# Macaron block on one core: pieces of the first two batches, the last batch and the tail put in another order, with eleven filler transposes

### What does this kernel compute?

```python
# x: (8, 512, 128) float32: 8 batches, 512 tokens, width 128; 16 heads of 64
def linear_attention(x, Wq, Wk, Wv, Wo):
    Q, K = phi(x @ Wq), phi(x @ Wk)              # phi(z) = elu(z) + 1, per head
    V = x @ Wv
    S, z = cumsum(K V^T over tokens), cumsum(K)  # causal
    out = (Q S) / max(Q z, 1e-6)
    return out @ Wo

def attn_block(x):
    x = x + linear_attention(layernorm(x, ln1_g, ln1_b), Wq, Wk, Wv, Wo)
    return x + gelu(layernorm(x, ln2_g, ln2_b) @ Wf1) @ Wf2     # Wf1: 128 x 512

def sign_ffn(x, w):
    return x @ sign(w).T

x = x + 0.5 * sign_ffn(layernorm(x), w)          # w: 128 x 128
x = x + attn_block(layernorm(x))
x = x + 0.5 * sign_ffn(layernorm(x), w)
```

### What does the change do?

In turns 0, 1 and 7 the q projection of pair 2 is issued ahead of turning k (already so in pair 0 of turns 0 and 1); in turn 0, eleven transposes whose result nobody reads follow it. ScalarE takes the exp of that q first too. In the same pairs the passes of the output projection go ahead of the k projection. In turns 0 and 1 the turning of the next batch's input goes from pair 6 to 7; in the others it stays in pair 6 but ahead of turning outputs. On ScalarE and VectorE, normalisations and high and low halves of weights move to other pairs. In the tail, VectorE makes the output rows ahead of the low half of the MLP's input, and TensorE puts one of two chunks of the late down projection between the turnings of the two halves.

```diff
+        def q_first(turn, p):
+
+            return (p == 0 and turn.late is None) or (p == 1 and (turn.front is None or turn.attn == 1))
...
 # TensorE
+                elif p == 7 and turn.front is not None and turn.late is None:
+                    turn_rows(turn, "xn_T", "ln1", turn.front)
...
-                elif p == 6 and turn.front is not None:
-                    turn_rows(turn, "xn_T", "ln1", turn.front)
+
+            def keep_busy(n, bank=None):
+
+                for _ in range(n):
+                    pe.transpose((av[1] if bank is None else bank)[:, 0:P], ident, ident)
...
-                    if scores_first:
+                    if q_first(turn, p):
                         project_q(b, p + 1)
+                    if b == 0 and p == 1:
+                        keep_busy(11, mx)
                     if p + 1 < NP:
                         turn_k(b, p + 1)
                     if not sign_first:
                         slot_a(turn, p)
-                    if p + 1 < NP and not scores_first:
+                    if p + 1 < NP and not q_first(turn, p):
                         project_q(b, p + 1)
+                    if q_first(turn, p):
+                        slot_of_passes(turn, p)
                     if p + 2 < NP and not scores_first:
                         project_k(b, p + 2)
-                    slot_of_passes(turn, p)
+                    if not q_first(turn, p):
+                        slot_of_passes(turn, p)
+                    if p == 6 and turn.front is not None and turn.late is not None:
+                        turn_rows(turn, "xn_T", "ln1", turn.front)
                     if p >= 2:
                         turn_out(b, p - 2)
...
             for g in range(2):
                 pe.wait_ge(rows_set["ln2"], (B - 1) * NC + (g + 1) * NH)
                 turned_half((ks[:], av[0])[g], tail_rows["ln2"], g).then_inc(tail_ln2_turned, 1)
-            late_down(2)
-            late_down(3)
+                late_down(2 + g)
...
 # ScalarE
+                    if p == 7 and a is not None and not late:
+                        attention_input(turn)
+                    if q_first(turn, p):
+                        exp_q(b, p + 1)
                     if p + 1 < NP:
                         copy_k_rows(b, p + 1)
+                    if p + 1 < NP and not q_first(turn, p):
                         exp_q(b, p + 1)
...
+                    if p == 6 and a is not None and late:
+                        attention_input(turn)
                     if p >= 2:
                         copy_out(b, p - 2)
...
-                    if p == 6 and a is not None:
-                        attention_input(turn)
...
-                    if p == 3 and b == 0:
+                    if p == 1 and b == 0:
+                        act.wait_ge(back_w_loaded, 16 * 3)
                         act.activation(wo_hi[:], wo_raw[:], ACT.Copy).then_inc(wo_hi_set, 1)
...
-                    if p == 2 and b == 0:
-                        act.wait_ge(back_w_loaded, 16 * 3)
+                    if p == 3 and b == 0:
                         act.activation(wf1_hi[:], wf1_raw, ACT.Copy).then_inc(wf1_hi_set, 1)
...
 # VectorE
-                    elif p == 5 and b == 0:
-                        normalise("ln1", a + 2, x1_all[:, a % KEPT, :], rows["ln1"])
...
-                    if p + 1 < NP:
-                        phi(b, p + 1, "q")
+                    if p == 7 and a is not None and late is None:
+                        low_half(turn)
                     mask_first = p == 0 and late is None
                     if mask_first:
                         mask(b, p)
+                    if p + 1 < NP:
+                        phi(b, p + 1, "q")
+                    if p == 1 and b == 0:
+                        normalise("ffn1", a + 2, x_rows, rows["ffn1"])
                     if p + 2 < NP:
                         phi(b, p + 2, "k")
...
-                    if p == 4 and b == 0:
+                    if p == 2 and b == 0:
                         dve.wait_ge(wo_hi_set, 1)
                         dve.tensor_tensor(wo_lo[:], wo_raw[:], wo_hi[:].bitcast(F32), ALU.subtract) \
                             .then_inc(wo_lo_set, 1)
-                    elif p == 4 and b == 1:
+                    elif p == 2 and b == 1:
                         dve.wait_ge(wf1_hi_set, 1)
                         dve.tensor_tensor(wf1_lo[:], wf1_raw, wf1_hi[:].bitcast(F32), ALU.subtract) \
                             .then_inc(wf1_lo_set, 1)
...
-                    elif p == 1 and b == 0:
-                        normalise("ffn1", a + 2, x_rows, rows["ffn1"])
...
-                    elif p == 2 and b == 0:
+                    elif p == 1 and b == 0:
                         normalise("in", b + 2, x1_all[:, b % KEPT, :], y0_all[:, b % KEPT, :])
...
-                    elif p == 3 and a is not None:
+                    elif p == (3 if b > 0 else 4) and a is not None:
                         normalise("ln1", a + 2, x1_all[:, a % KEPT, :], rows["ln1"])
...
-                    elif p == 6 and a is not None:
+                    elif p == 6 and a is not None and late is not None:
                         low_half(turn)
...
-            mlp_low_half(tail)
+            dve.wait_ge(u_hi_set, B - 1)
+            dve.tensor_scalar(uT[:], mx[:], gb[:, 2:3], gb[:, 3:4], ALU.mult, ALU.add).then_inc(mx_drained, 1)
             normalise_out(B - 1, NP - 1)
+            dve.wait_ge(mx_drained, tail.mx("mlp_T"))
+            dve.tensor_tensor(u_lo[:], uT[:], u_hi[:].bitcast(F32), ALU.subtract).then_inc(u_lo_set, 1)
```

More of the change, by code:

```diff
@@ L795, in sign_ffn_half @@
                 return last
-            def keep_busy(n):
-                for _ in range(n):
-                    pe.transpose(av[1][:, 0:P], ident, ident)
             keep_busy(6)
```

### What does the profiler show before the change?

The page is one execution under the profiler, slowest core; times in us unless marked ns, Lnnn a source line. Parts: engine busy times, 40 slices in busy tenths (PEclk is TensorE's granted clock), DMA queues, the critical chain, the costliest instruction groups (busy, mean ns, idle before and its releaser), DMA issues.

```text
span 521.3 us, 19242 instructions
## 1 busy us (share of the span) xinstructions
PE 501.8 (96%) x8294; PEld 418.0 (80%) x8294; DVE 393.8 (76%) x1041; ACT 328.0 (63%) x655; POOL 157.3 (30%) x177
## 2 busy tenths in 40 slices
PE   5989899999999999999999999999999999999996
PEld 4668777878888878888888888888888887788876
DVE  5769787787688876897778986788768885678754
ACT  4657666667556676567656775567755667567452
POOL 5014321243033430533305322143403342033322
PEclk9989999999999999999999999999999999999999
DMA  7000000000000000001000010000100000000001
GB/s 227 21 3 23 3 2 23 3 3 3 2 23 3 13 12 17 9 3 23 1 21 3 3 23 1 23 3 4 23 1 3 3 19 5 3 3 3 23 1 40
DMA packets 11906, 8.10 MB, mean 16 GB/s; under 512 B 1456, under 2 KB 11312, under 8 KB 11824
## 3 DMA queue, kind: packets, MB, share of 16 engines
q1 hardware_dynamic: 10992, 6.49, 4.6%
q10 hardware_dynamic: 832, 0.39, 0.3%
HBM read 4.79 MB, written 2.10 MB: 13 GB/s over the span
## 4 chain that ended last, share of the span: by engine, by line
PE 74%; ACT 13%; DVE 7%; issue 3%; POOL 1%; DMA 0%; DVEq 0%; ACTq 0%
PE pr_k L515 8%; PE pr_q L515 7%; PE scs L664 7%; PE avs L701 5%; PE pr_k L628 5%; PE avs L682 5%; PE mx L498 4%; PE ks L645 4%; PE mx L467 3%; PE ks L621 3%; PE mx L452 3%; PE mx L468 3%; PE mx L469 2%; PE scs L515 2%; PE avs L515 2%
## 5 line engine op out<-in xcount | busy, mean ns | idle before, releaser
L372 POOL TENSOR_TENSOR oT_lo<-oT,oT_hi 128x512 fp32r<-128x512 f32 x63 | 81.0, 1286 | 153.9 <-ACT oT L1010 153.9
L1182 DVE TENSOR_TENSOR probs<-scs,causal 128x1024 f32<-128x1024 f32 x64 | 78.1, 1220 | 10.4 <-PE scs L664 9.7
L1167 DVE SCALAR_TENSOR_TENSOR kT<-e_k,r_k 128x512 f32<-128x512 f32 x64 | 44.1, 690 | 27.3 <-ACT r_k L978 27.2
L1167 DVE SCALAR_TENSOR_TENSOR qT<-e_q,r_q 128x512 f32<-128x512 f32 x64 | 44.6, 697 | 23.9 <-ACT r_q L985 23.5
L984 ACT ACTIVATE e_q<-pr_q 128x512 f32<-128x512 f32 x64 | 38.3, 599 | 35.0 <-PE pr_q L515 35.0
L664 PE MATMUL scs<-qT,kT 64*64 64x128 f32 (+1 forms) x2048 | 54.8, 245 | 0.0
L996 ACT ACTIVATE k_rows<-pr_k 128x384 f32<-128x384 f32 x64 | 31.4, 491 | 31.1 <-PE pr_k L628 31.1
L664 PEld LDWEIGHTS scs<-qT,kT 64*64 64x64 f32 x2048 | 48.9, 134 | 1.5 <-issue 1.5
L1195 DVE SCALAR_TENSOR_TENSOR o_rows<-rden,avs 128x256 f32<-128x256 f32 x128 | 48.1, 417 | 2.2
L977 ACT ACTIVATE e_k<-pr_k 128x512 f32<-128x512 f32 x64 | 38.6, 603 | 17.0 <-PE pr_k L515 16.9
L701 PE MATMUL avs<-v_aug,probs 128*64 128x65 f32 x1024 | 43.9, 228 | 0.0
(11 more groups left out here) (239 smaller groups left out, 1239.9 us busy)
## 6 DMA issues: line engine op xcount, KB each, us to landing
x_in<-in_L_attn_x SPq DMA_DIRECT2D x15, 64.0 KB, 2.4
x_in<-in_L_attn_x SPq DMA_DIRECT2D x7, 128.0 KB, 2.1
out<-x SPq DMA_DIRECT2D x7, 128.0 KB, 1.9
out<-x SPq DMA_DIRECT2D x14, 64.0 KB, 2.1
w_raw<-in_L_attn_Wv SPq DMA_DIRECT2D x1, 512.0 KB, 4.2
w_raw<-in_L_attn_Wk SPq DMA_DIRECT2D x1, 512.0 KB, 4.9
w_raw<-in_L_attn_Wq SPq DMA_DIRECT2D x1, 512.0 KB, 5.8
wo_raw<-in_L_attn_Wo SPq DMA_DIRECT2D x1, 512.0 KB, 6.6
```

Source lines behind the costliest of these rows:

```text
L372: pool.tensor_tensor(oT_lo[:, p, :], oT[:, p % 2, :], oT_hi[:, p, :].bitcast(F32), ALU.subtract) \
L1167: dve.scalar_tensor_tensor(to[:, p % 3, :], e[:], 1.0, r[:], ALU.min, ALU.add).then_inc(phi_set, 1)
L1182: dve.tensor_tensor(probs[:, p % 2, :, :, :].rearrange("p e (n m) t -> p (e n) (m t)", m=2), scs[:].rearrange("p e (n m) -> p (e n) m", n= ...
```

### What were the times without the change?

| | |
|---|---|
| device time, median of 3 | 523.59 us |
| the profiled execution's own time | 523.05 us |
| its span in the trace | 521.3 us |
| PE busy | 501.8 us (96%) |
| DVE busy | 393.8 us (76%) |
| ACT busy | 328.0 us (63%) |
| POOL busy | 157.3 us (30%) |
| chain that ended last, by engine | PE 74%, ACT 13%, DVE 7%, issue 3% |
| three passes of one projection (q or k) at the full clock, in the chain | 0.70 us |
| four 128x128 transposes on PE, in the chain | 0.44 us |
| mean granted clock of TensorE | 0.994 |

### What was predicted before the run?

The prediction took TensorE to bound the kernel almost everywhere. Gains in turn 0, turn 1, turn 7 and the tail, 2.6 + 0.8 + 0.7 + 0.7 = 4.8 us, gave 518.8 us, range 516.2 to 521.6 us.

### Did it help?

Change in run time: -0.77%.

The changed kernel took 519.39 us (median of 4 runs, 519.16 to 519.68) against 523.47 us of the kernel before in the same session (4 runs, 523.13 to 523.87): ratio 0.9923, 95% interval 0.9912 to 0.9935. It is 4.1 us faster, by 0.8%.

A forecast was written before the change was run, and what follows sets the result against it.

The forecast's parts named there:

- TensorE bounds the kernel, only idle time and clock can be won.: Steady turns: TensorE busy 99.72 of 100 us; only idle time and clock in turns 0, 1, 7 and tail can be won.
- In turn 0 the moved projection and the fillers fill the wait of 1.8 us, which keeps the clock up: 0.7 + 1.7 = 2.4 us.: Start of pair 1: projection (0.70 us) and eleven fillers (1.2 us) fill the wait for phi; 2.4 us won with clock.
- Turn 0 in all: 2.6 us.: All of turn 0: 2.6 us won, including some VectorE waits removed by spreading normalisations and weight halves over other pairs.
- Turn 1: 0.8 us.: Between 110 and 120 us, turned input and its low half leave pair 6; 0.8 of 1.2 us idle won.
- Turn 7: 0.7 us.: The early q projection fills 0.7 us of the remaining wait for k.
- The tail: 0.7 us.: Early output rows win a 0.3 us wait, down projection between halves most of a 0.6 us wait: 0.7 us together.
- The steady turns stay as they are.: In the steady turns, TensorE busy 99.72 of 100 us, no gain was expected.
- The way to slower that was named: VectorE's earlier pieces delay phi and mask, clock falls twice, 3 us lost: 525 us; chance of slower by over 0.2% 0.05.

### Why was the prediction right, and where its steps were not?

The forecast was 518.8 us, within 516.2 to 521.6 us; measured were 519.39 us, against 523.47 before. The direction and the sum held, but the sum was right by luck: its steps missed by up to 1.05 us each way, and the errors cancelled.

The main cause of the gain is TensorE's waits in three places, and no one of them stands for the whole. In the tail, other work now stands where TensorE waited for normalised rows and output rows: with the tail's two edits undone the kernel took 1.26 us more. In turns 2 to 6, a bank of PSUM (the memory that TensorE writes to) comes free earlier and a short wait for output rows is covered: with turning the input put back behind the outputs in pair 6 it took 1.14 us more. In turn 0, TensorE's clock no longer falls: the kernel before took 0.9 us more in the 13 of its 22 runs with the lower mean clock, and the changed one without fillers had none such in 9. Some 1.1 us more are small waits in turns 0, 1 and 7, read from the two traces. Without the clock that is 3.5 us, and against those runs of before that kept their clock the changed kernel without fillers is faster by 3.5 and 3.4 us. With it the sum is 4.4 us where the result's medians show 4.1; the clocks of the four runs of before in that session are not on record, and the start of the first scores, which the change doesn't touch, alone differs by up to 0.9 us between executions.

- **TensorE bounds the kernel, only idle time and clock can be won.** Right: its busy time was 501.8 us before and 502.7 after, with eleven matmuls more.
- **In turn 0 the moved projection and the fillers fill the wait of 1.8 us, which keeps the clock up: 0.7 + 1.7 = 2.4 us.** Wrong in three ways. First, a misread condition: `q_first` for pair 1 holds for turns 1 and 7 alone, so in turn 0 no projection was moved there (the change's description says so of turn 0 too, and is wrong in that), and its 0.7 us never existed. Second, the clock was over-sized: from turning k to the scores of pair 1 the kernel took 3.92 us at the low clock and 2.54 us at the full one, 1.38 us, and of the 1.31 us won from the scores of pair 0 up to those 0.39 were given back by pair 4, at waits for phi of k (0.30) and for the states (0.33) in place of one for normalised rows (0.31): 0.92 us net. The forecast took all of the 1.7 us that the clock lacked in the windows as won, but TensorE's pieces did not take twice as long at half the clock: three passes of the q projection took 1.28 against 0.71 us. Third, the fillers were named as what keeps the clock up. They can do it: added alone to the kernel before they gave 522.51 us and no mean clock below 0.998 in 10 runs. They are not needed here: without them the changed kernel took 519.11 and 519.44 us in two sessions, with the mean clock at 0.999 or more in 9 of 9 runs. The reordering alone splits the 1.8 us of idle time into 0.4 and 1.4 us; whether it is this split that keeps the clock up stays open.
- **Turn 0 in all: 2.6 us.** From the scores of pair 0 to those of pair 7 it was 1.56 us (1.31 - 0.39 + 0.64). Spreading VectorE's pieces helped less than it seems: with the low halves of two weights put back to pair 4 the kernel took 519.55 us against 519.44, since a wait removed at one pair came back at the next.
- **Turn 1: 0.8 us.** 0.25 us. Moving the turned input from pair 6 to 7 won 0.44 us, its own length, as it fills a wait for output rows; two waits for output rows of 0.29 and 0.26 us stayed, and the new order in pair 1 cost 0.14 us: the wait for phi of k there (0.32 us) is gone, but the output projection, now ahead of the k projection, waits 0.27 us for VectorE.
- **Turn 7: 0.7 us.** The q projection of pair 2, moved ahead of turning k, does fill the wait (0.86 us in the trace of the kernel before), but ScalarE now makes exp of that q ahead of its copy of turned k, and the k projection waits 0.34 us for that copy. 0.25 us were left.
- **The tail: 0.7 us.** Mechanism right, size too small: 1.26 us. The waits in the profile's list (0.3 and 0.6 us) are counted from modelled ends (two transposes are shown with 0.38 us where the next piece starts 0.22 us after them); from start to start the gaps that closed were 0.4 and 0.8 us.
- **The steady turns stay as they are.** The step that failed most: they won 0.21 us in each of five turns, 1.05 us in the trace. They showed 99.72 of 100 us busy, and that was taken for "nothing to win". Of the 0.21 us some 0.13 are the sign layer's in pair 7: it writes the bank mx, which ScalarE freed late (at 239.05 us in turn 3 of the kernel before, 0.05 us ahead of the sign layer's start). Another 0.10 us are at the turning of output rows in pair 6, and 0.02 us are lost elsewhere.

On the clock, one and the same kernel had the lower mean clock or not, 13 of 22, with 0.9 us between. The forecast, made from one profile, took this for a fixed cost. The Trainium skill ("TensorE: Matmul & The Clock Gate", "Part 1: The HAM clock gate") says of the slow matmuls at a kernel's start that their number is "run-variable". These runs show such a variation for a fall in mid-kernel.

The way to slower that was named, VectorE's pieces ahead of phi delaying it until the clock falls again, shows in its first half only: with the normalisation of 1.0 us ahead of phi of k TensorE waits 0.30 us for that phi in turn 0, in place of 0.31 us for the normalised rows themselves in the kernel before, and the clock stays at 1.00.

### What carries over to other kernels?

Where the busiest engine is at 99.7%, still look at start-to-start distances of one repeated unit and at the bank or buffer that each piece needs: 0.2 us that no wait list shows, times five turns, was a quarter of this gain. Before a filler is put into a wait, see in several runs how often the clock falls there, and whether moved work alone stops it; here eleven transposes won nothing that the moved work had not won. A piece taken from ahead of one wait on a full queue lands ahead of the next; count what is left over a whole turn, not at the pair where the wait went.

### What did the runs show of the hardware that was not expected?

- The granted clock of the same program differed between executions: 0.994 to 0.996 in 13 of 22 runs of the kernel before (medians 523.54 and 523.76 us), 0.997 to 1.000 in the other 9 (522.60 and 522.86 us).
- In the profiled run of the kernel before, an idle time of 1.80 us in one piece was followed by a fall to 0.50 for about 3 us, but 9 of 22 runs of this kernel kept a mean clock of 0.997 or more. With idle times of 0.38 and 1.40 us and 1.5 us of work between them, the mean clock was 0.999 or more in 9 of 9 runs.
- The idle time that the profile shows ahead of a TensorE instruction was less than what filling it gave back: 0.63 us shown, 0.84 us won.
